# A stack of four graph layers: norms of the last layer moved to ScalarE, tile 0 weighed first, late flips spread, two more rows turned by VectorE

## The chip, the cores and the metric

The program runs on one core of a Trainium2 chip. The metric is the device time of one execution in microseconds. TensorE multiplies and transposes (by a product with the identity), VectorE, ScalarE and GpSimd work element by element, SyncE issues the DMAs. Each engine works through its own list of instructions in order and waits at semaphores for the others.

## The reference

There are 8 graphs (batches) of 2048 nodes with 64 features, and one weighted adjacency matrix of 2048x2048 for each, in float32. Four layers follow one another, each with a residual and a norm over the features without gain (`ln`):

```
ln(x)    = (x - mean(x)) / sqrt(var(x) + 1e-5)
layer 0:  K = 0.5*(adj + adj^T) * sigmoid(U @ U^T);  d = rsqrt(max(rowsum(K), 1e-12))
          x = ln(x + w_scale * (d K d) @ x)
layer 1:  h = relu(adj @ (h @ W + b)) three times (widths 128, 128, 128), then h @ Wout + bout, times the mask
          x = ln(x + h)
layer 2:  x = ln(x + ((adj @ x) / columnsum(adj)) @ W_neighbors + x @ W_self + bias)
layer 3:  A = adj + I;  r = rowsum(A)^-0.5
          x = ln(x + relu(r A r @ (x @ W_l3)))
```

## The kernel before

The matrix is cut into T = 16 rows of 128 (row I is 128x2048). All of adj^T lies in SBUF as `adjT` (128 x 16 x 2048), because every product reads it as the moving operand. Batches run one after the other; within a batch the layers follow in the reference's order.

*Filling adjT.* Each row of the next batch is loaded to SBUF and transposed into its column block of adjT. There are two ways. A row is **flipped**: TensorE transposes its 16 blocks through PSUM banks 4 to 7 in two halves (`flip_row`), and ScalarE copies each half to adjT (`keep_row`); flip n waits for the copy of flip n-1 (`adjT_ready`). Or it is **turned**: its DMA re-orders it in 32x32 blocks (`load_turned`, four DMAs with small packets) and VectorE transposes it in place of TensorE (`turn_row`). Rows 0 to 5 are turned straight from such loads, rows 6 and 7 (`RELAID`) are first re-ordered into a DRAM buffer (`relay`) during layer 1 and later loaded from there. The order of the rows is `T_ORDER` = 0..11, 15, 14, 13, 12; four slots of `rows` hold all but rows 4 (`EXTRA`) and 5 (`SPLIT`), so row 8's load waits for row 2 to be gone, row 15's for row 8, and so on. Column blocks of adjT may be overwritten only when the product of layer 3 over them is done: there are four such products (groups g of four blocks), and `FLIP_AFTER` puts flips between their matmuls. For rows 6 to 15 only a part is transposed at this time (`LEFT`: 4 or 8 blocks are left out).

*Late flips.* The 18 quads of blocks left out (`LATE`) are flipped in layer 0, between the tiles, by TensorE (`flip_late`) and copied by ScalarE (`keep_late`). `LATE_AT[i]` = (between, behind) says how many at tile i: so many between the logits of the two halves, and so many behind the products. Before, that is 0, 5, 3, 2, 2, 2, 2, 1, 1 for tiles 0 to 8. Tile 8's addition waits for 16 of them (`late_ready`, in both `add_row`), tile 12's for all 18. A row's late quads also gate the load of the row that takes its slot (`load_K`).

*Layer 0*, in 16 tiles i with J = 15 - i. VectorE and GpSimd add row J of adj and row J of adjT (`add_row`: GpSimd columns 0 to 1023 at L1291, VectorE 1024 to 2047 at L990, `add_columns`). TensorE makes the logits of half h in PSUM (`logits`, L515), ScalarE their sigmoid there (L788), VectorE multiplies sum and sigmoid and sums the row (`weigh`, L1014, one for each half). GpSimd takes the power -0.5 of the degree (L1275), ScalarE scales the features (L808), TensorE multiplies (L575). VectorE's list per tile is weigh(i,0), weigh(i,1), the degree (L1053), add_row(i+1).

*The end of layer 3 and the start of the next batch.* For each group g of four row blocks: TensorE's product ends, ScalarE copies it (`keep_agg`, L833), TensorE multiplies by a small matrix (`post_L3`, L565), VectorE scales it (L1253), adds the residual with the relu into the buffer `yv` (L1255), takes statistics (L972, L975) and adds epsilon (L977); GpSimd takes the power (L1275, `norm`); VectorE normalises to `xb` (L983, four instructions of 128x64), and SyncE stores it. VectorE's list in this stretch is: turn rows 0 to 3, 6 and 7; group 0 with row 4 between variance and normalising; group 1 with row 5 there; group 2; `begin_first_tile` of the next batch (columns 1024 to 1535 of tile 0's sum, then weigh(0,0)); group 3; then in the next `batch` the rest of tile 0's sum, add_row(1), weigh(0,1), degree, weigh(1,0) and so on. GpSimd's list: powers of groups 0 to 2, its add of tile 0, power of group 3, and its add of tile 1, which waits until all of the norms are done (`x_ready`). ScalarE's: copies of rows 8, 9 and the copy of product 2, of rows 10, 11, sigmoid (0,0), product 3, then rows 15, 14, 13, 12 and sigmoid (0,1). SyncE stores all four groups before the first load for layer 0.

## Time and profile before

| | |
|---|---|
| median of 3 executions | 2332.92 us (2332.76 to 2336.24) |
| the profiled execution | 2329.95 us |
| its span | 2328.2 us |
| TensorE busy | 2155.7 us, 93% |
| VectorE busy | 1885.6 us, 81% |
| ScalarE busy | 1300.1 us, 56% |
| GpSimd busy | 735.7 us, 32% |
| DMA | 239.88 MB, 103 GB/s over the span |

The span runs from the first instruction to the last in the profile. In the rows PE is TensorE, DVE VectorE, ACT ScalarE, POOL GpSimd and SP SyncE; a q behind the engine is its queue, where it issues DMAs. A row of a timeline has the start in us, the duration in us, engine, line, operation, what is written<-read by the program's names, shapes, how many instructions were merged, and in brackets the engine's idle time before it and what ended it. A row of groups has busy us and the mean ns of one, then the idle us before and what ended most of it. Busy shares are averages over stages with different limits, and an engine's idle time costs only where it lies on the chain.

### The profile page before, as it was taken

How to read it: one execution, taken by the hardware profiler on the slowest of the kernel's cores; microseconds unless marked ns; L12 is line 12 of the kernel's file. 1: busy time of each engine (PE TensorE's matmuls, PEld its weight loads, DVE VectorE, ACT ScalarE, POOL GpSimd, SP SyncE). 2: the span in 40 equal slices, each digit the busy share in tenths (PEclk: the TensorE clock that was granted, in tenths of full speed). 3: DMA queues.
4: the chain of work that ended last, by engine and by line, in shares of the span. 5: the costliest groups of instructions: out<-in, count | busy, mean ns of one | idle time of the engine just before them, and what ended most of it. 6: DMA issues, size and time to landing. Idle time of an engine off the chain costs nothing.

```text
span 2328.2 us, 30232 instructions
## 1 busy us (share of the span) xinstructions
PE 2155.7 (93%) x10473; PEld 1214.9 (52%) x10520; DVE 1885.6 (81%) x3883; ACT 1300.1 (56%) x1642; POOL 735.7 (32%) x601
## 2 busy tenths in 40 slices
PE   6899988999889998899988999889998899988998
PEld 5258542584426844268442684427744277432863
DVE  2999689995899958999589895898858888699874
ACT  6677246771477715767057661667616675166750
POOL 1800338003370034700356003650036401373022
PEclk9999999999999999999999999999999999999999
DMA  7620565206652066420764207632176222661000
GB/s 272 229 37 1 91 211 178 37 1 100 219 161 37 1 107 232 141 37 1 131 229 121 37 5 145 236 95 37 16 159 235 70 37 33 167 231 32 1 1 10
DMA packets 567531, 239.88 MB, mean 103 GB/s; under 512 B 539990, under 2 KB 540884, under 8 KB 553428
## 3 DMA queue, kind: packets, MB, share of 16 engines
q1 hardware_dynamic: 567380, 237.95, 39.6%
q8 instruction: 85, 1.39, 0.2%
q14 instruction: 66, 0.54, 0.1%
HBM read 233.57 MB, written 18.87 MB: 108 GB/s over the span
## 4 chain that ended last, share of the span: by engine, by line
PE 60%; DVE 26%; issue 6%; POOL 3%; ACT 2%; DMA 2%; POOLq 0%; DVEq 0%
PE ps L539 20%; DVE work L1014 11%; PE ps L551 10%; PE ps L553 10%; PE ps L552 10%; DVE work L990 6%; DVE adjT L1005 3%; PE ps L655 3%; PE ps L565 2%; POOL rstd L1275 2%; DMA rows<-in_adj 2%; PE ps L643 1%; PE ps L575 1%; DVE xa L983 1%; PE ps L501 1%
## 5 line engine op out<-in xcount | busy, mean ns | idle before, releaser
L1146 DVE TENSOR_TENSOR adj_lo<-adjT,adj_hi 128x1024 fp32r<-128x1024 f32 x512 | 614.1, 1223 | 70.7 <-PE ps L553 35.9
L859 ACT ACTIVATE adj_hi<-adjT 128x1024 fp32r<-128x1024 f32 x512 | 541.0, 1060 | 171.4 <-PE ps L553 171.4
L1275 POOL TENSOR_TENSOR rstd<-var,neghalf 128x4 f32<-128x4 f32 (+1 forms) x136 | 139.6, 1027 | 1437.7 <-DVE var L977 1350.1
L551 PE MATMUL ps<-adj_hi,msg_hi 128*128 128x512 f32 x1024 | 408.8, 399 | 1.0
L553 PE MATMUL ps<-adj_hi,msg_lo 128*128 128x512 f32 x1024 | 399.1, 390 | 0.0
L552 PE MATMUL ps<-adj_lo,msg_hi 128*128 128x512 f32 x1024 | 398.9, 390 | 0.0
L788 ACT ACTIVATE ps<-ps 128x1024 f32<-128x1024 f32 x256 | 259.1, 1015 | 165.4 <-PE ps L515 165.3
L1014 DVE SCALAR_TENSOR_TENSOR work<-ps,work 128x1024 f32<-128x1024 f32 x256 | 305.8, 1222 | 25.4 <-ACT ps L788 18.1
L1291 POOL TENSOR_TENSOR work<-rows,adjT 128x1024 f32<-128x1024 f32 x128 | 305.6, 2387 | 51.4 <-DMA rows<-in_adj 43.3
L833 ACT ACTIVATE work<-ps 128x512 f32<-128x512 f32 x96 | 57.2, 596 | 472.2 <-PE ps L539 409.4
L575 PE MATMUL ps<-work,xs 128*64 128x512 f32 x1024 | 260.3, 610 | 8.9 <-ACT xs L808 8.9
L539 PE MATMUL ps<-adjT,xo 128*64 128x512 f32 x1024 | 236.5, 619 | 19.6 <-DVE xo L1104 19.6
L515 PE MATMUL ps<-umov,ustat 128*128 128x512 bf16 x465 | 148.0, 396 | 99.4 <-DVE work L1014 87.3
L539 PE MATMUL ps<-adjT,work 128*64 128x512 f32 x1024 | 232.3, 597 | 0.0
L539 PE MATMUL ps<-adjT,xa 128*64 128x512 f32 x1024 | 230.3, 597 | 1.4 <-DVE xa L983 1.4
L551 PEld LDWEIGHTS ps<-adj_hi,msg_hi 128*128 128x128 f32 x1024 | 192.5, 188 | 45.5 <-issue 6.0
L553 PEld LDWEIGHTS ps<-adj_hi,msg_lo 128*128 128x128 f32 x1024 | 192.2, 188 | 40.8
L552 PEld LDWEIGHTS ps<-adj_lo,msg_hi 128*128 128x128 f32 x1024 | 192.6, 188 | 38.7 <-issue 1.9
L990 DVE TENSOR_TENSOR work<-rows,adjT 128x1024 f32<-128x1024 f32 (+1 forms) x136 | 173.6, 1281 | 37.1 <-DMA rows<-in_adj 32.9
L1275 POOL TENSOR_TENSOR dl<-deg,neghalf 128x1 f32<-128x1 f32 x128 | 174.8, 1366 | 58.9 <-DVE deg L1053 58.2
L539 PEld LDWEIGHTS ps<-adjT,xo 128*64 128x64 f32 x1024 | 74.0, 142 | 169.8 <-issue 145.6
L841 ACT ACTIVATE adj_hi<-adjT 128x2048 fp32r<-128x2048 f32 x80 | 152.8, 1910 | 2.3
(101 smaller groups left out, 2332.7 us busy)
## 6 DMA issues: line engine op xcount, KB each, us to landing
rows<-in_adj SPq DMA_DIRECT2D x108, 1024.0 KB, 4.9
rows<-in_adj SPq DMA_DIRECT2D x80, 512.0 KB, 5.7
rows<-in_adj SPq DMA_DIRECT2D x112, 256.0 KB, 4.6
relaid<-in_adj SPq DMA_DIRECT2D x56, 256.0 KB, 5.1
rows<-relaid SPq DMA_DIRECT2D x14, 768.0 KB, 4.3
work<-in_adj SPq DMA_DIRECT2D x28, 256.0 KB, 4.3
xa<-in_x SPq DMA_DIRECT2D x32, 128.0 KB, 2.5
half_sums<-work SPq DMA_DIRECT2D x256, 0.5 KB, 2.1
```

The source lines that it names most:

```text
L539: last = pe.matmul(ps[o * C:(o + 1) * C, bank, :], feats[:, k + o, :], adjT[:, k + o, g * GN:(g + 1) * GN], start=(k == 0), stop=(k + 2 == T))
L551: pe.matmul(ps[:, g, :], msg_hi[:, k, :], adj_hi[:, h, o, :], start=(k == 0), stop=False)
L552: pe.matmul(ps[:, g, :], msg_hi[:, k, :], adj_lo[:, l, o, :], start=False, stop=False)
L553: last = pe.matmul(ps[:, g, :], msg_lo[:, k, :], adj_hi[:, h, o, :], start=False, stop=(k + 1 == T))
L575: last = pe.matmul(ps[o * C:(o + 1) * C, half, :], xs[:, i % 2, :], work[:, WORK_OF[i % WORKS], g * GN:(g + 1) * GN], start=(i == 0), stop ...
L788: act.activation(ps[:, bank:bank + 2, :], ps[:, bank:bank + 2, :], ACT.Sigmoid).then_inc(sigmoid_done, 1)
L859: act.activation(adj_hi[:, n % HI_SLOTS, :, :], piece(n), ACT.Copy).then_inc(hi_ready, 1)
L990: return dve.tensor_add(work[:, WORK_OF[i % WORKS], lo:hi], rows[:, K_slot(J), lo:hi], adjT[:, J, lo:hi])
L1014: dve.scalar_tensor_tensor(part, ps[:, bank:bank + 2, :].rearrange("p a n -> p (a n)"), 0.5, part, ALU.mult, ALU.mult, accum_out=kpart[:, ...
L1146: dve.tensor_sub(adj_lo[:, n % LO_SLOTS, :, :], piece(n), adj_hi[:, n % HI_SLOTS, :, :].bitcast(fp32)).then_inc(lo_ready, 1)
L1275: pool.tensor_tensor(dst, base, neghalf[:, 0:cols], ALU.pow).then_inc(done, 1)
L1291: pool.tensor_add(work[:, WORK_OF[i % WORKS], 0:POOL_COLS], rows[:, K_slot(J), 0:POOL_COLS], adjT[:, J, 0:POOL_COLS]).then_inc(pool_added, 1)
```

## The change

- `RELAID` is rows 6 to 9: rows 8 and 9 are re-ordered in DRAM as well, loaded from there and turned by VectorE, behind the variance of group 0 and once product 2 is done; their flips and copies are gone.
- `LATE_AT` gives 2 late quads in tile 0 (behind), 2 in each of tiles 1 to 7 (one between, one behind), 1 in tiles 8 and 9.
- VectorE no longer normalises in layer 3. It adds the residual in place in `xb`, takes the variance (`variance_L3`), and after the power computes -mean*rstd (`shift_L3`, one instruction of 128x4); ScalarE normalises with scale and bias (`norm_L3`, four activations of 128x64). In ScalarE's list groups 0 and 1 stand behind the copies of rows 10 and 11 and ahead of sigmoid (0,0), group 2 ahead of the copies of rows 15, 14, 13, 12, and group 3 in the next batch's tile 10 (`LAST_NORM_AT`); in the last batch all stand at the end.
- VectorE's list: weigh(0,1), its degree and group 3's shift now stand ahead of add_row(1).
- GpSimd's add of tile 1 no longer waits for the norms; it stands in `begin_first_tile`, ahead of group 3's power, and waits for VectorE's first part of tile 0 (`first_added`) and for row 15's copy.
- SyncE stores group 3 of a batch behind the next batch's loads for layer 0.

```
-    RELAID = [SPLIT + 1, SPLIT + 2]
+    RELAID = [*range(SPLIT + 1, SPLIT + 5)]
...
-    LATE_AT = [(0, 0), (2, 3), (1, 2)] + [(1, 1)] * 4 + [(1, 0)] * 2 + [(0, 0)] * (T - 9)
+    LATE_AT = [(0, 2)] + [(1, 1)] * 7 + [(1, 0)] * 2 + [(0, 0)] * (T - 10)
...
+    LAST_NORM_AT = 10
-    FLIP_AFTER = {(2, 14): (8, 10), (3, 2): (10, 11), (3, 6): (11, 12)}
+    FLIP_AFTER = {(3, 2): (10, 11), (3, 6): (11, 12)}
...
+                def norm_L3(b, g):
+                    act.wait_ge(shift_ready, b * NG + (g + 1))
+                    for t in range(g * G, (g + 1) * G):
+                        last = act.activation(xb[:, t, :], xb[:, t, :], ACT.Identity, bias=shift[:, t:t + 1],
+                                              scale=rstd[:, t:t + 1])
+                    last.then_inc(x_ready, 1)
...
+                    if g == NG - 1 and not is_last:
+                        for n in range(FIRST, FIRST + 2):
+                            keep_row(b + 1, n)
+                        norm_L3(b, 0)
+                        for n in range(FIRST + 2, FIRST_BARE):
+                            keep_row(b + 1, n)
+                        norm_L3(b, 1)
+                        sigmoid(b + 1, 0, 0)
...
+                norm_L3(b, 2)
+                if is_last:
+                    norm_L3(b, NG - 1)
+                else:
                     for n in range(FIRST_BARE, NT):
                         keep_row(b + 1, n)
...
-                add_row(1)
                 for i in range(T):
...
                     dve.tensor_scalar(deg[:, J:J + 1], kpart[:, J, 0:1], kpart[:, J, 1:2], DEG_EPS,
                                       ALU.add, ALU.max).then_inc(deg_ready, 1)
-                    if i >= 1 and i + 1 < T:
+                    if b and i == 0:
+                        shift_L3(b - 1, NG - 1)
+                    if i + 1 < T:
                         add_row(i + 1)
...
                     sum_L3(b, g, result, seen, grp)
-                    variance(yv[g % 2])
+                    variance_L3(g)
+                    if g == 0 and not is_last:
+                        dve.wait_ge(acc_done, b * ACC_ALL + (ACC_L3 + 3))
+                        for I in RELAID[2:4]:
+                            turn_row(b + 1, I)
                     if g < 2 and not is_last:
                         turn_row(b + 1, (EXTRA, SPLIT)[g])
-                    normalise(b, X_L3, g, xb, yv)
+                    if g < NG - 1 or is_last:
+                        shift_L3(b, g)
...
+            def shift_L3(b, g):
+                lo, hi = g * G, (g + 1) * G
+                dve.wait_ge(rstd_ready, b * X_ALL + (X_L3 + g + 1))
+                dve.scalar_tensor_tensor(shift[:, lo:hi], moments[:, lo:hi, 0], -1.0, rstd[:, lo:hi],
+                                         ALU.mult, ALU.mult).then_inc(shift_ready, 1)
...
                 add_row(b, 0)
+                pool.wait_ge(first_added, b + 1)
+                pool.wait_ge(adjT_ready, b * N1 + 2 * (NT - SLOTS + 1))
+                add_row(b, 1)
...
-                pool.wait_ge(adjT_ready, b * N1 + 2 * (NT - SLOTS + 1))
-                if b:
-                    pool.wait_ge(x_ready, b * X_ALL)
-                add_row(b, 1)
```

## Rows read from the trace of the kernel before

**Rows 1.** The page: the chain by engine, and a costliest group.

```profile
PE 60%; DVE 26%; issue 6%; POOL 3%; ACT 2%; DMA 2%; POOLq 0%; DVEq 0%
...
L515 PE MATMUL ps<-umov,ustat 128*128 128x512 bf16 x465 | 148.0, 396 | 99.4 <-DVE work L1014 87.3
```

**Rows 2.** Timeline of VectorE, 880 to 924 us: start, duration, what, idle time before.

```profile
880.49 0.39 DVE L1253 TENSOR_TENSOR work<-ps,dinv 128x256 f32<-128x256 f32 x1
...
893.16 0.42 DVE L1253 TENSOR_TENSOR work<-ps,dinv 128x256 f32<-128x256 f32 x1 [0.51 <-PE ps L565]
...
896.42 3.01 DVE L983 TENSOR_SCALAR xb<-work,moments,rstd 128x64 f32<-128x64 f32 x4 [1.12 <-POOL rstd L1275]
...
906.12 3.36 DVE L990 TENSOR_TENSOR work<-rows,adjT 128x1024 f32<-128x1024 f32 x1
...
909.40 1.21 DVE L1014 SCALAR_TENSOR_TENSOR work<-ps,work 128x1024 f32<-128x1024 f32 x1
...
914.19 1.22 DVE L990 TENSOR_TENSOR work<-rows,adjT 128x1024 f32<-128x1024 f32 x1
...
923.98 1.22 DVE L990 TENSOR_TENSOR work<-rows,adjT 128x1024 f32<-128x1024 f32 x1
```

**Rows 3.** Timeline of TensorE in the same stretch.

```profile
874.37 5.37 PE L539 MATMUL ps<-adjT,work 128*64 128x512 f32 x24
...
882.43 1.09 PE L501 MATMUL ps<-ident,rows 128*128 128x128 f32 x8 [1.67 <-DMA rows<-in_adj]
...
901.93 0.81 PE L515 MATMUL ps<-umov,ustat 128*128 128x512 bf16 x3 [0.97 <-ACT adjT L780]
...
910.68 1.03 PE L515 MATMUL ps<-umov,ustat 128*128 128x512 bf16 x2 [7.06 <-DVE work L1014]
```

**Rows 4.** Timeline of ScalarE in the same stretch.

```profile
895.97 1.08 ACT L780 ACTIVATE adjT<-ps 128x512 f32<-128x512 f32 x2
...
899.16 1.08 ACT L780 ACTIVATE adjT<-ps 128x512 f32<-128x512 f32 x2 [0.32 <-PE ps L501]
...
900.57 1.08 ACT L780 ACTIVATE adjT<-ps 128x512 f32<-128x512 f32 x2 [0.32 <-PE ps L501]
...
902.35 1.93 ACT L788 ACTIVATE ps<-ps 128x1024 f32<-128x1024 f32 x2 [0.70 <-PE ps L515]
```

**Rows 5.** Timeline of GpSimd in the same stretch.

```profile
895.38 1.01 POOL L1275 TENSOR_TENSOR rstd<-var,neghalf 128x4 f32<-128x4 f32 x1 [4.78 <-DVE var L977]
...
896.35 2.36 POOL L1291 TENSOR_TENSOR work<-rows,adjT 128x1024 f32<-128x1024 f32 x1
```

**Rows 6.** Groups by line and shape, whole execution: busy us, mean ns | idle.

```profile
L998 DVE STREAM_TRANSPOSE adjT<-xo 128x1024 f32<-128x1024 f32 x7 | 8.7, 1238 | 0.0
...
L1167 DVE TENSOR_TENSOR invdeg<-tiny 128x16 f32<-128x16 f32 x8 | 1.4, 175 | 0.3
...
L1212 DVE TENSOR_TENSOR dinv<-dinv,tiny 128x16 f32<-128x16 f32 x8 | 2.8, 348 | 30.2 <-POOL dinv L1275 30.2
...
L808 ACT ACTIVATE xs<-xa,dl 128x64 f32<-128x64 f32 x128 | 43.6, 341 | 18.9 <-POOL dl L1275 18.9
...
L788 ACT ACT_TABLE_LOAD x1 | 1.3, 1283 | 0.0
```

**Rows 7.** Timeline of SyncE's DMA queue, 878.9 us; DMA issues from 865 to 900.

```profile
878.94 0.33 SPq L365 DMA_DIRECT2D rows<-in_adj  x1
...
rows<-in_adj SPq DMA_DIRECT2D x10, 512.0 KB, 5.1
```

**Rows 8.** Timelines of GpSimd, ScalarE and VectorE in tiles 6 to 8.

```profile
937.06 2.37 POOL L1291 TENSOR_TENSOR work<-rows,adjT 128x1024 f32<-128x1024 f32 x1
...
934.68 0.60 ACT L794 ACTIVATE adjT<-ps 128x512 f32<-128x512 f32 x1 [0.56 <-PE ps L532]
...
939.25 1.25 DVE L990 TENSOR_TENSOR work<-rows,adjT 128x1024 f32<-128x1024 f32 x1
```

**Rows 9.** Timeline of VectorE in batch 0, tile 4.

```profile
65.55 1.22 DVE L990 TENSOR_TENSOR work<-rows,adjT 128x1024 f32<-128x1024 f32 x1
```

More of the change, by code:

```diff
@@ L149, in adjacency_stack_kernel @@
         rstd = sb("rstd", [P, T])
+        shift = var
         xs = sb("xs", [P, 2, C])
@@ L235, in adjacency_stack_kernel @@
         rstd_ready = sem("rstd_ready")
+        shift_ready = sem("shift_ready")
+        first_added = sem("first_added")
         x_ready = sem("x_ready")
@@ L435, in batch @@
                     load_K(b, J)
+                if b:
+                    store(b - 1, NG - 1)
                 if not last:
@@ L464, in batch @@
                     load_lefts(b + 1)
-                for g in range(NG):
+                for g in range(NG if last else NG - 1):
                     store(b, g)
@@ L823, in batch @@
                         unit += 1
+                    if b and i == LAST_NORM_AT:
+                        norm_L3(b - 1, NG - 1)
                 scale_features(T - 1)
@@ L910, in batch @@
                 for g in range(NG):
-                    if not is_last:
-                        for n in ((), (), range(FIRST, SLOTS * 2), range(SLOTS * 2, FIRST_BARE))[g]:
+                    if g == NG - 1 and not is_last:
+                        for n in range(FIRST, FIRST + 2):
                             keep_row(b + 1, n)
-                        if g == NG - 1:
-                            sigmoid(b + 1, 0, 0)
+                        norm_L3(b, 0)
[3 more added lines that the diff above has]
+                        sigmoid(b + 1, 0, 0)
                     if g >= 2:
@@ L918, in batch @@
                     keep_agg(ACC_L3, g, g % 3)
-                if not is_last:
+                if is_last:
+                    norm_L3(b, 0)
+                    norm_L3(b, 1)
+                norm_L3(b, 2)
+                if is_last:
+                    norm_L3(b, NG - 1)
+                else:
                     for n in range(FIRST_BARE, NT):
@@ L1022, in begin_first_tile @@
                 dve.wait_ge(adjT_ready, b * N1 + 2 * (NT - SLOTS))
-                add_columns(0, POOL_COLS, (T - SLOTS) * P)
+                add_columns(0, POOL_COLS, (T - SLOTS) * P).then_inc(first_added, 1)
                 dve.wait_ge(pool_added, b * T + 1)
@@ L1228, in batch @@
                     dve.wait_ge(acc_done, b * ACC_ALL + (ACC_L3 + 2))
-                    for I in RELAID:
+                    for I in RELAID[0:2]:
                         turn_row(b + 1, I)
@@ L1234, in batch, with variance_L3 @@
                     sum_L3(b, g, result, seen, grp)
-                    variance(yv[g % 2])
+                    variance_L3(g)
[3 more added lines that the diff above has]
+                            turn_row(b + 1, I)
                     if g < 2 and not is_last:
                         turn_row(b + 1, (EXTRA, SPLIT)[g])
-                    normalise(b, X_L3, g, xb, yv)
+                    if g < NG - 1 or is_last:
+                        shift_L3(b, g)
+            def variance_L3(g):
+                lo, hi = g * G, (g + 1) * G
+                for t in range(lo, hi):
+                    last = dve.bn_stats(stats[:, t, :], xb[:, t, :])
+                link(last)
+                for t in range(lo, hi):
+                    last = dve.bn_aggr(moments[:, t, :], stats[:, t, :])
+                link(last)
+                dve.tensor_scalar(var[:, lo:hi], moments[:, lo:hi, 1], LN_EPS, None, ALU.add).then_inc(var_ready, 1)
+            def shift_L3(b, g):
+                lo, hi = g * G, (g + 1) * G
+                dve.wait_ge(rstd_ready, b * X_ALL + (X_L3 + g + 1))
+                dve.scalar_tensor_tensor(shift[:, lo:hi], moments[:, lo:hi, 0], -1.0, rstd[:, lo:hi],
+                                         ALU.mult, ALU.mult).then_inc(shift_ready, 1)
             def sum_L1(b, g, result, seen):
@@ L1254, in sum_L3 @@
                 seen(X_L3, g)
-                link(dve.scalar_tensor_tensor(yv[g % 2], yv[g % 2], 0.0, xb[:, g * G:(g + 1) * G, :], ALU.max, ALU.add))
+                mine = xb[:, g * G:(g + 1) * G, :]
+                link(dve.scalar_tensor_tensor(mine, yv[g % 2], 0.0, mine, ALU.max, ALU.add))
             dve.wait_ge(u_flipped, 2 * NG)
@@ L1364, in batch @@
                         begin_first_tile(b + 1)
-                    norm(X_L3, g)
+                    pool.wait_ge(var_ready, b * X_ALL + (X_L3 + g + 1))
+                    power(rstd[:, g * G:(g + 1) * G], var[:, g * G:(g + 1) * G], G, rstd_ready)
             pool.wait_ge(u_split, 1)
```

## Prediction

> **What bounds the kernel now.** First the page. The chain that ended last is TensorE for 60% and VectorE for 26% [rows 1]; VectorE's part is the first layer, where a tile is added and weighed. The matmuls of the logits (L515) sat idle for 99.4 us, 87.3 of it until a weighing of VectorE [rows 1]. Then the timelines of one change of batch (from the third to the fourth; it occurs 7 times, once for each batch but the last, as the count of L998 in [rows 6] shows), engine by engine. I call tile i of the next batch A(i) for VectorE's add_row and W(i,h) for its two weighings.
>
> The reader is to see three things there. TensorE's logits behind the last flips end at 902.7, two late flips follow, and then it stands idle for 7.06 us until 910.68 [rows 3]. ScalarE is done with the flips' copies at 901.65 and with both sigmoids at 904.28 [rows 4], so the second half of tile 0 could be weighed from 904.3 on. VectorE comes to it only at 909.40 [rows 2]: it is held by the norm of group 2 for 3.01 us instead of 1 (GpSimd's A(0) started 0.07 us ahead of it [rows 5]), by the norm of group 3, and by A(1), which stands ahead of W(0,1) and takes 3.36 us instead of 1.22, since GpSimd's part of tile 1 runs at the same time. After that A(2) starts at 914.19 and A(4) at 923.98: 9.79 us for two tiles, where the loop later takes 3.82 a tile (A(8) at 939.25 in [rows 8] is four tiles and 15.27 us after A(4)); the excess of 2.15 us is waits for sigmoids behind the five late flips crowded into tile 1 and three into tile 2. From A(4) on VectorE is full and anything later moves one for one. So A(4) is the mark: what it gains, the batch gains.
>
> **The change, part by part, in the times of this stretch.** The sum is made against this execution's own 2329.95 us (span 2328.2); the median of the three runs is 2332.92, so 2.97 is added by carrying the difference over.
>
> *Rows 8 and 9 turned by VectorE.* TensorE loses two flips (1.09 each) and the 1.67 us wait for row 9 ahead of 882.43 [rows 3]; the third product still ends at 879.74, so the fourth's first eight matmuls, 1.9 us, end at 881.5. What is late next is row 10: issued at 878.94, 5.1 us to landing [rows 7], so its flip starts at 884.1, not 885.3. From there TensorE is some 1.3 us ahead, and the post-product of group 2 ends at 891.7. VectorE gains two transposes of 128x1024, 1.2 us each by L998 [rows 6]. It runs the sum and variance of group 0 from 880.5 to 882.6 as before (2.2 us, as from 893.16 to the power at 895.38, [rows 2, 5]), then rows 8 and 9 to 884.9, the extra row to 887.2, group 1 to 889.4, the split row to 891.6, group 2 from 891.75 to 893.9. Before, group 2 began at 893.16: 1.4 us gained. The two transposes are paid by the 1.7 us for which VectorE waited there and by the norm that left. The larger relay (8 more DMAs of 256 KB, ahead of the loads of rows 1, 2 and 0) falls in the two wide products, where DMA stands nearly still: 0. Row 15's load now waits for row 8 to be turned (883.8 instead of 880.8), but the loads queue behind one another until some 886 anyhow, and nobody needs it before 894: 0.
>
> *Norms on ScalarE.* There are four norms a batch, one for each group. VectorE loses 4 x 0.98 us and gains four shifts on 128x4 (0.17 each, like its smallest operations). But shift and norm of group 2 stand in ScalarE's queue ahead of the copies of rows 15, 14, 13 and 12, and behind the copies are the flips, the logits, sigmoid (0,1) and the whole next batch. GpSimd's power of group 2 ends at 894.95, and GpSimd goes straight on to A(0), 2.36 us, to 897.3. The shift has two SBUF inputs. The nearest row is L1212: 128x16 with two SBUF inputs takes 348 ns beside a GpSimd add, when L1167, of the same kind and size, takes 175 with no add beside it [rows 6]; and A(1) of 906.12 and the norm of 896.42 both ended with the GpSimd add beside them [rows 2, 5]. Bounds for the shift: 0.17 (it slips by) to 2.5 us (it waits the add out). I take 2.5. The norm on ScalarE: four activations of 128x64 at 0.34 with 0.1 overlap, as L808 [rows 6]: 1.06, bounds 0.8 to 1.4. So the first copy starts at 898.5 instead of 895.97; the four rows take 1.41 each once they are limited by the exchange of banks (899.16 to 900.57, [rows 4]), and end at 903.8 (901.65 before). Logits 904.1, sigmoid (0,1) 904.5 to 905.5. This part by itself costs 2.1 us of the chain, hidden before by VectorE's own queue.
>
> By the Trainium skill, "SBUF — State Buffer", section "SBUF: two separate sides", VectorE's operation with two SBUF inputs and a GpSimd operation that reads SBUF share a port pair as an exclusive lock, and the second fully blocks. The rows of L1212, L983 and L990 agree; by that rule the shift takes the 2.5 us that I take from rows, and without it the sum would be the second rival's.
>
> *Tile 0 weighed first.* VectorE: shift 2 to 897.5, its part of tile 0 to 898.2, W(0,0) to 899.3, group 3's sum. GpSimd's A(1) now runs ahead of the power, from row 15's copy at 899.7 to 902.0, and holds group 3's second operation, so the variance ends at 904.1, the rest of tile 0 at 904.7. Still ahead of the sigmoid: covered by 0.8 us. W(0,1) then starts at 905.5 instead of 909.40. Behind it come the sum of the halves, shift 3 (0.17) and A(1), which meets no GpSimd add any more: 907.1 to 908.35 (bounds 1.22 and, were GpSimd's A(1) still running, 3.36). W(1,0) 908.4, W(1,1) 909.55, A(2) at 911.0 instead of 914.19.
>
> *Late flips spread, tiles 1 to 4.* With two a tile, as in tiles 3 to 6 before, sigmoids (1,1) and (2,0) end at 908.9 and 911.1, ahead of W(1,1) and W(2,0). So the tiles take 3.82 at once: A(4) at 911.0 + 7.65 = 918.65 against 923.98. Gain 5.3 us at each of 7 changes, 37.1 us. Bounds 3.2 (the waits of 2.15 stay) to 7.6 (the shift slips by, the copies end 2.3 us earlier, and VectorE's own queue puts W(0,1) at 903.25).
>
> *Late flips spread, tile 8.* Here the change gives back. A(8), on both engines, waits for 16 late blocks. Before, the counts per tile are 5, 3, 2, 2, 2, 2: the 16th is flipped behind tile 6 and copied at 934.68 to 935.28; GpSimd's A(8) starts at 937.06, VectorE's at 939.25 and ends at 940.50, and W(8,0) follows at once [rows 8]. After it they are 2, 2, 2, 2, 2, 2, 2, 2: the 16th is the second of tile 7, one period of 3.82 later: copied 938.5 to 939.1. GpSimd's A(8) is held until 939.14, and VectorE's A(8) is wanted at 939.25: and two such adds don't run side by side (A(1) at 906.12, [rows 2]). One after the other they take 2.36 + 1.22, so W(8,0) starts at 942.75: 2.2 us late, or 2.4 where VectorE is first. I take 2.3, in all 8 batches: 18.4 us. Nothing behind it has slack (VectorE is full), so it stays. Bounds 0 (the block comes before GpSimd is free at 937.06) to 2.6.
>
> *The rest.* Batch 0 has no transition: there A(4) started at 65.55 [rows 9] behind waits of some 1.2 us for sigmoids; with A(1) moved behind W(0,1) the same rule gives 65.2: 0.4 gained. Norm 3 on ScalarE at tile 10 takes 1.06 us where the engine, without late flips, idles over 1 us before each first sigmoid, and the sigmoid is 0.9 ahead of its weighing: 0; without that cover 0.2 to 1 a batch. The store of group 3 goes behind the loads of the tiles and no longer holds them: 0. The end of the last batch changes one norm of 0.98 for a shift, a handover and a norm of 1.06, and saves group 2's norm ahead of group 3's sum: -0.2.
>
> Sum: -37.1 + 18.4 - 0.4 - 0.2 = -19.3 us. 2329.95 becomes 2310.6, and the median 2332.92 becomes 2313.6. Its own range: 4.3 to 6.3 us a change and 2.0 to 2.6 a batch, 2304 to 2323.
>
> **The rivals.** *No stall at tile 8.* If the 16th block is there in time, the 18.4 us don't fall due: 2332.9 - 37.7 = 2295.2. For it: only one block decides, and an engine order shifted by 2 us would do. Against: the same pair of positions can be read in tile 6, where the copy ends at 935.28, only 0.15 us ahead of where VectorE's A(7) stands (a period before 939.25).
>
> *The shift slips by.* Then 2.3 us more are gained at each change, 16 in all: 2297.5. For it: its operands are tiny, and a power of GpSimd holds nobody. Against: L1212 is as tiny and waited.
>
> *The sigmoids stay late.* Tile 0 is weighed sooner, but ScalarE, with the copies ending 2.1 us later, stays behind in tiles 1 to 3: the 2.15 us remain, and another 0.5 falls on the chain. Gain 2.65 a change, 18.6, against 18.4 of tile 8: 2332. For it: ScalarE's second sigmoid of a tile ends 0.1 to 0.3 us ahead of its weighing, a thin cover.
>
> *Slower: the tables.* The norm's function (Identity) has its table apart from the sigmoid's. A load takes 1.28 us, and before there were two in all [rows 6]. Then one falls ahead of the norms, one ahead of sigmoid (0,1), both in the chain of copies, and two around the norm at tile 10, where 3.6 us of work meet 2.0 of slack: 2.56 + 1.6 = 4.2 us a change. The net gain is 5.3 less 2.6 of tile 8 (18.4/7), so it turns at 2.7, and with 4.2 it is 10 us slower: 2343. For it: Identity with a bias runs nowhere before. Against: Copy and Relu alternate with the sigmoid without a load. The same turning point holds for anything else ahead of row 15's copy.
>
> By the Trainium skill, "ScalarE: Activation LUTs", section "Table sets: the hidden batching unit", cheap functions, identity among them, are in every set, which speaks against this rival; the trace has no Identity to confirm it.
>
> **How the numbers follow.** The sum 48%, no stall 13%, the slipping shift 16%, late sigmoids 13%, the slower case 10%. Faster by over 0.2% (4.7 us, about what a measurement of this kernel tells from no change): 47 + 13 + 16 and 4 of the late sigmoids, 80%. Within it: 6 (5 of the late sigmoids and 1). Slower: 4 + 10 = 14. The range is 2290 to 2328: it holds the sum and the two faster rivals singly, and leaves out those two together (2279), half the late sigmoids and the tables.
>
> **What would show it.** Right: 7 gaps of TensorE before the logits of tile 1 shrink from 7 us to under 3; W(0,1) starts within 0.3 us of sigmoid (0,1)'s end; shift 2 ends with GpSimd's A(0); A(1) on VectorE takes 1.2 us; at tile 8 of every batch, batch 0 too, GpSimd's add waits for a late copy and VectorE's add takes some 3.4 us. Wrong: copies of row 15 that start by 896.5 in this stretch, an A(8) of 1.25 us, waits of VectorE for sigmoids in tiles 1 to 3, or more than two table loads.

## The result

The changed kernel takes 2352.4 us (median of 5 runs, 2345.52 to 2353.97); the kernel before, timed beside it, 2332.92 (2332.76 to 2338.64, 5 runs). The ratio is 1.0070, 95% interval 1.0053 to 1.0087: the change makes the kernel 0.7% slower, where 0.8% faster was forecast. The profiled spans are 2352.2 and 2328.2 us, 24.0 apart.

The page of the changed kernel: the chain by engine, the granted clock in 40 slices, and the logits' matmuls, which answer to [rows 1].

```profile
PE 68%; DVE 20%; issue 5%; ACT 3%; POOL 3%; DMA 2%; POOLq 0%; DVEq 0%; ACTq 0%
...
PEclk9999989999899998999989999899999999999999
...
L521 PE MATMUL ps<-umov,ustat 128*128 128x512 bf16 x465 | 148.7, 394 | 71.5 <-DVE work L1039 45.9
```

TensorE's share of the chain rose from 60% to 68%, VectorE's fell from 26% to 20%. The clock row was all nines before and has five eights now. The logits wait less than before (71.5 us, 45.9 of it for a weighing, against 99.4 and 87.3). So the wait at which the change aimed did shrink, and the time was lost somewhere else.

The same change of batch as in the prediction starts 10.20 us later here (the first turned row at 878.56, at 868.36 before). Counted from that instant, in us (W(0,1) and A(4) are the prediction's names for a weighing and an addition of VectorE):

| | before | forecast | measured |
|---|---|---|---|
| flip of row 10 | 16.96 | 15.7 | 15.73 |
| VectorE's sum of group 2 | 24.80 | 23.4 | 26.74 |
| ScalarE's copy of row 15 | 27.61 | 30.1 | 33.68 |
| last copy ends | 33.29 | 35.4 | 40.64 |
| W(0,1) | 41.04 | 37.1 | 42.45 |
| A(4) | 55.62 | 50.3 | 56.42 |

The forecast is right to 0.03 us at the flip of row 10 and 3.3 us off at the next mark. TensorE's timeline answers to [rows 3]; start, duration, what, idle time before.

```profile
894.29 1.83 PE L507 MATMUL ps<-ident,rows 128*128 128x128 f32 x8 [2.63 <-DMA rows<-in_adj]
...
895.92 1.81 PE L571 MATMUL ps<-wks,work 128*128 128x64 f32 x8
...
897.66 3.68 PE L545 MATMUL ps<-adjT,work 128*64 128x512 f32 x8
...
901.27 1.09 PE L507 MATMUL ps<-ident,rows 128*128 128x128 f32 x8
...
907.50 1.09 PE L507 MATMUL ps<-ident,rows 128*128 128x128 f32 x8
...
912.95 5.61 PE L507 MATMUL ps<-ident,rows 128*128 128x128 f32 x24 [3.46 <-ACT adjT L786]
```

Eight transposes take 1.09 us at 901.27 and 1.83 at 894.29, behind 2.63 us of waiting for row 10's DMA. The post-product behind them takes 1.81 (1.10 elsewhere), the eight matmuls of 897.66 take 3.68 instead of 1.94: together 3.2 us lost. Then the same again: 3.46 us idle for ScalarE's copy, and three flips in 5.61 us. The windows of the changed kernel show why; the columns are busy time and count of the five engine rows, then the granted clock (PEclk), the DMA share and GB/s.

```profile
887.00:894.00 7.00, 4.66 (x22) 1.29 (x18) 6.86 (x16) 0.60 (x1) 1.02 (x1) 1.00 0.79 260
...
894.00:902.00 8.00, 7.71 (x31) 4.75 (x32) 7.42 (x16) 1.23 (x3) 1.01 (x1) 0.57 0.77 282
...
902.00:909.00 7.00, 6.95 (x43) 3.61 (x42) 2.66 (x14) 5.29 (x12) 1.47 (x2) 1.00 0.76 233
...
913.00:919.00 6.00, 5.57 (x24) 4.49 (x24) 2.71 (x10) 3.67 (x7) 3.38 (x2) 0.55 0.11 25
```

The clock is 1.00 up to the idle time, 0.57 over the 8 us behind it (0.5 is 1.2 GHz of 2.4), 1.00 again, and 0.55 from 913 to 919 us, where the three flips stand. I call a stretch at half clock a dip. In the kernel before, TensorE idled 1.67 us ahead of its flip of row 9 [rows 3] and the clock over the 8 us behind it was 1.00. Behind its idle time of 7.06 us the clock was 0.60:

```profile
883.00:891.00 8.00, 8.00 (x51) 4.26 (x51) 6.18 (x18) 3.26 (x6) 1.71 (x2) 1.00 0.87 332
...
911.00:917.00 6.00, 5.78 (x24) 3.93 (x24) 3.83 (x7) 4.29 (x7) 5.49 (x4) 0.60 0.43 135
```

VectorE, for [rows 2], and ScalarE, for [rows 4]:

```profile
905.30 0.42 DVE L1301 TENSOR_TENSOR work<-ps,dinv 128x256 f32<-128x256 f32 x1 [3.08 <-PE ps L571]
...
908.57 2.29 DVE L1285 SCALAR_TENSOR_TENSOR var<-moments,rstd 128x4 f32<-128x4 f32 x1 [1.12 <-POOL rstd L1324]
...
921.01 1.22 DVE L1039 SCALAR_TENSOR_TENSOR work<-ps,work 128x1024 f32<-128x1024 f32 x1 [1.08 <-ACT ps L794]
...
922.48 1.22 DVE L1015 TENSOR_TENSOR work<-rows,adjT 128x1024 f32<-128x1024 f32 x1
...
926.27 1.25 DVE L1015 TENSOR_TENSOR work<-rows,adjT 128x1024 f32<-128x1024 f32 x1
...
932.26 1.23 DVE L1039 SCALAR_TENSOR_TENSOR work<-ps,work 128x1024 f32<-128x1024 f32 x1 [0.91 <-ACT ps L794]
...
934.98 1.22 DVE L1015 TENSOR_TENSOR work<-rows,adjT 128x1024 f32<-128x1024 f32 x1
```

```profile
910.90 1.43 ACT L810 ACTIVATE xb<-xb,var,rstd 128x64 f32<-128x64 f32 x4 [2.63 <-DVE var L1285]
...
912.24 1.05 ACT L786 ACTIVATE adjT<-ps 128x512 f32<-128x512 f32 x2
...
914.08 0.60 ACT L786 ACTIVATE adjT<-ps 128x512 f32<-128x512 f32 x1 [0.79 <-PE ps L507]
...
918.60 0.60 ACT L786 ACTIVATE adjT<-ps 128x512 f32<-128x512 f32 x1 [0.20 <-PE ps L507]
...
919.90 1.01 ACT L794 ACTIVATE ps<-ps 128x1024 f32<-128x1024 f32 x1 [0.70 <-PE ps L521]
```

VectorE waits 3.08 us for group 2's late post-product. Its shift at 908.57 takes 2.29 us, the norm behind it 1.43, and row 15's copy starts at 912.24. The copies end at 919.20, the sigmoid at 920.91, and W(0,1) starts 0.1 behind it: ScalarE's chain, which TensorE's slow flips stretch, now sets the next batch's start. Tile 3 has a wait of 0.91 us for a sigmoid; its interval, from one tile's degree to the next, is 1.06 us longer than the others, and without that A(4) would stand 0.3 us ahead of before.

At tile 8 VectorE, GpSimd and TensorE do this (for [rows 8]):

```profile
950.26 1.21 DVE L1015 TENSOR_TENSOR work<-rows,adjT 128x1024 f32<-128x1024 f32 x1
...
953.77 1.22 DVE L1039 SCALAR_TENSOR_TENSOR work<-ps,work 128x1024 f32<-128x1024 f32 x1 [2.30 <-POOL work L1340]
```

```profile
950.53 3.15 POOL L1340 TENSOR_TENSOR work<-rows,adjT 128x1024 f32<-128x1024 f32 x1 [2.45 <-ACT adjT L800]
```

```profile
955.06 0.61 PE L521 MATMUL ps<-umov,ustat 128*128 128x512 bf16 x2 [2.44 <-DVE work L1039]
...
957.17 2.99 PE L581 MATMUL ps<-work,xs 128*64 128x512 f32 x8
```

GpSimd waited 2.45 us for the 16th late quad, VectorE got its addition in first (950.26), GpSimd's add ended at 953.68, and W(8,0) had waited 2.30 us. TensorE idled 2.44 us for it, and eight matmuls behind that take 2.99 instead of 1.94: here too the clock fell, and in six of the eight batches the interval to tile 10's degree is 0.7 to 0.9 us longer than 3.82, by a late sigmoid; in the other two TensorE has no dip behind tile 8.

Over the whole span the 24.0 us split like this, by the starts of the degrees: the 8 loops over the tiles 16.7 us longer, the stretches between them 8.0, the start 0.9 shorter, the end 0.2 longer.

### The profile page after: what moved, and what is told of

It is laid out like the page before. It is cut to its first block, busy times and chain, and to the rows that moved or that the text cites. A ratio compares the mean times of both kernels' runs of the same rounds, so it can differ in the third digit from the quotient of the medians.

```text
span 2352.2 us, 30058 instructions
## 1 busy us (share of the span) xinstructions
PE 2177.2 (93%) x10361; PEld 1222.8 (52%) x10408; DVE 1867.2 (79%) x3801; ACT 1328.9 (56%) x1742; POOL 741.9 (32%) x601
## 3 DMA queue, kind: packets, MB, share of 16 engines
q1 hardware_dynamic: 682964, 252.63, 43.5%
## 4 chain that ended last, share of the span: by engine, by line
PE 68%; DVE 20%; issue 5%; ACT 3%; POOL 3%; DMA 2%; POOLq 0%; DVEq 0%; ACTq 0%
PE ps L545 19%; PE ps L557 9%; PE ps L559 9%; PE ps L558 9%; DVE work L1039 6%; PE ps L581 6%; DVE adjT L1030 4%; PE ps L507 3%; PE ps L521 3%; DVE work L1015 3%; PE ps L661 2%; PE ps L571 2%; PE ps L538 2%; POOL rstd L1324 2%; DMA rows<-in_adj 1%
## 5 line engine op out<-in xcount | busy, mean ns | idle before, releaser
L1340 POOL TENSOR_TENSOR work<-rows,adjT 128x1024 f32<-128x1024 f32 x128 | 310.7, 2427 | 78.0 <-DMA rows<-in_adj 42.4
L581 PE MATMUL ps<-work,xs 128*64 128x512 f32 x1024 | 267.7, 629 | 9.0 <-ACT xs L822 9.0
L545 PE MATMUL ps<-adjT,work 128*64 128x512 f32 x1024 | 242.1, 621 | 0.0
L521 PE MATMUL ps<-umov,ustat 128*128 128x512 bf16 x465 | 148.7, 394 | 71.5 <-DVE work L1039 45.9
L1015 DVE TENSOR_TENSOR work<-rows,adjT 128x1024 f32<-128x1024 f32 (+1 forms) x136 | 159.7, 1175 | 59.2 <-DMA rows<-in_adj 32.0
```

Source lines behind the costliest of these rows:

```text
L545: last = pe.matmul(ps[o * C:(o + 1) * C, bank, :], feats[:, k + o, :], adjT[:, k + o, g * GN:(g + 1) * GN], start=(k == 0), stop=(k + 2 == T))
L581: last = pe.matmul(ps[o * C:(o + 1) * C, half, :], xs[:, i % 2, :], work[:, WORK_OF[i % WORKS], g * GN:(g + 1) * GN], start=(i == 0), stop ...
L1015: return dve.tensor_add(work[:, WORK_OF[i % WORKS], lo:hi], rows[:, K_slot(J), lo:hi], adjT[:, J, lo:hi])
L1340: pool.tensor_add(work[:, WORK_OF[i % WORKS], 0:POOL_COLS], rows[:, K_slot(J), 0:POOL_COLS], adjT[:, J, 0:POOL_COLS]).then_inc(pool_added, 1)
```

## The experiments

Every kernel was timed beside the kernel before; the ratio is to that. The changed kernel's own ratio, 1.0070, comes from a session of its own, so a gain over it, (1.0070 - ratio) x 2333 us, is uncertain by 5 to 7 us. "The change takes" so many us gives the time from the first turned row to the first degree of the next batch: 41.3 to 42.9 us in the kernel before (mean 42.1), 43.2 to 44.1 in the changed kernel (mean 43.6; forecast 38.4). All edits are to the changed kernel.

### The 16th late quad back in tile 6

```
-    LATE_AT = [(0, 2)] + [(1, 1)] * 7 + [(1, 0)] * 2 + [(0, 0)] * (T - 10)
+    LATE_AT = [(0, 2)] + [(1, 2)] * 2 + [(1, 1)] * 4 + [(1, 0)] * 2 + [(0, 0)] * (T - 9)
```

> The changed kernel with three late quads in tiles 1 and 2 instead of two, so that the 16th is copied in tile 6, as before. Theory 1 (tile 8's additions wait for the 16th quad, 2.2 us in each of 8 batches): interval from degree 7 to degree 8 falls from 6.05 to 3.82 us in every batch, time 2352.4 - 17.8 = 2334.6 us. Rival (the interval has another cause, or the extra quads in tiles 1 and 2 hold the sigmoids up by as much): 2345 us or more, or 2352 if nothing moves. The waits in tiles 3 and 10 stay either way.

Measured: 2329.95 us, ratio 0.9974 (0.9962 to 0.9986), 22.4 us faster than the changed kernel. The interval from degree 7 to 8 is 3.82 again, with an addition and a weighing back to back:

```profile
936.02 1.33 DVE L1015 TENSOR_TENSOR work<-rows,adjT 128x1024 f32<-128x1024 f32 x1
...
937.38 1.22 DVE L1039 SCALAR_TENSOR_TENSOR work<-ps,work 128x1024 f32<-128x1024 f32 x1
```

The forecast of tile 8 holds. It gave 4.6 us more than expected, which is within the uncertainty; the trace shows that two waits went that were said to stay: tile 10's, in the six batches that had it, since TensorE no longer idles in tile 8, and all but 0.2 us of tile 3's, whose dip is gone. A loop over the tiles takes 57.55 us instead of 59.7 to 61.4. Two of the seven changes here have both dips only half as long, 3.4 us each instead of 6.8: they take 41.5 and 41.8 us, the other five 43.5 to 43.8, by the same program and behind idle times of the same size (2.4 to 3.0 us).

### The flips of rows 10 and 11 one step later

```
-    FLIP_AFTER = {(3, 2): (10, 11), (3, 6): (11, 12)}
+    FLIP_AFTER = {(3, 6): (10, 11), (3, 10): (11, 12)}
```

> The changed kernel with the flips of rows 10 and 11 one step later among the matmuls of the fourth product (after k = 6 and k = 10 instead of 2 and 6), so that row 10 has landed when TensorE comes to it. Theory 1 (TensorE's 2.63 us of idleness is followed by a granted clock of half, and that costs some 3.3 us at each change of batch): no idle time before row 10's flip, the eight matmuls after it take 1.9 us instead of 3.7, clock 1.0 there, time 2352.4 - 7 x 3.3 = 2329 us, or down to 2320 if later dips of the clock go too. Rival (the clock is not on the chain, only VectorE's queue): within 5 us of 2352.

Measured: 2336.04 us, ratio 0.9992 (0.9981 to 1.0003), 18 us faster, 7 us short of the 2329 expected. No idle time stands ahead of the flip and the clock behind it is full; the change falls to 40.07 us, 3.5 less. But TensorE now idles 2.0 to 2.1 us later, ahead of the last post-product, and a dip of 10.2 us begins there in six of the seven changes (in the other one of 6.8 us, 3 us later). The loops over the tiles take 4.8 us more in all. This edit removes the wait as well as the dip, so it doesn't tell the two apart; the next two do.

### The idle time filled with useless work

```
+            def filler(bank, count):
+                for _ in range(count):
+                    pe.transpose(ps[:, bank, 0:P], ident[:, :], ident[:, :])
...
+                            if (g, k) == (3, 2):
+                                filler(6, 20)
                             for n in range(*FLIP_AFTER[g, k]):
...
                         post_L3(NG - 1)
+                        if not is_last:
+                            filler(0, 24)
```

> The changed kernel with useless transposes on TensorE (their result is never read) in its two idle stretches: 20 ahead of row 10's flip (2.6 us, as long as the wait for its DMA), 24 behind the last group's post-product (3.1 us, the wait for ScalarE's copy of row 15). No wait is removed and nothing can start earlier by them. Theory 1 (half clock after idleness): both stretches behind them run at clock 1.0, flips of rows 14 to 12 come every 1.41 us, gain 3.3 + 1.3 and up to 0.9 in tile 3 at each of 7 changes: 2313 to 2320 us. Rival (the waits themselves, not the clock): 2352 or slower.

Measured: 2315.5 us, ratio 0.9908 (0.9891 to 0.9926), 38 us faster. TensorE's timeline and one window of this kernel:

```profile
877.88 2.40 PE L496 MATMUL ps<-ident 128*128 128x128 f32 x20
...
880.12 1.09 PE L512 MATMUL ps<-ident,rows 128*128 128x128 f32 x8
...
881.99 1.94 PE L550 MATMUL ps<-adjT,work 128*64 128x512 f32 x8
...
891.92 2.79 PE L496 MATMUL ps<-ident 128*128 128x128 f32 x24
...
895.56 1.06 PE L512 MATMUL ps<-ident,rows 128*128 128x128 f32 x8 [0.84 <-ACT adjT L795]
...
898.37 1.06 PE L512 MATMUL ps<-ident,rows 128*128 128x128 f32 x8 [0.34 <-ACT adjT L795]
```

```profile
880.00:888.00 8.00, 7.95 (x52) 4.71 (x51) 7.86 (x19) 3.48 (x8) 1.20 (x2) 1.00 0.89 305
```

The clock is 1.00 where the changed kernel had 0.57, and the matmuls take 1.94. No change of batch has a dip ahead of its first degree. The change takes 38.3 to 39.0 us; the forecast had 38.4. The ratio makes 2311 us of the 2332.92 before, and the forecast was 2313.6. That it comes so close is in part luck: the waits at tile 10, some 5 us in all, were not forecast, and neither was that the stretches from the last degree to the first turned row are together 4.9 us shorter than before. One reservation: in the stretch shown row 10's flip came 15.27 us behind the first turned row, 0.46 less than in the changed kernel, and that part is the DMA's, not the clock's.

The first filling alone:

> The changed kernel with the first of the two fillings alone: 20 useless transposes ahead of row 10's flip, where TensorE otherwise idles 2.63 us for its DMA. The second idle stretch (3.46 us for ScalarE's copy of row 15) stays. Theory 1 (each idle stretch brings its own half clock, the first costs some 3.3 us a change and the second some 1.7): the matmuls behind row 10's flip run at clock 1.0, the flips of rows 14 to 12 at 0.5, from the first turned row to the first degree 43.5 - 3.3 = 40.2 us, time 2352.4 - 23 = 2329 us. Rival (the second dip follows from the first alone): 38.6 us and 2315, as with both fillings.

Measured: 2329.13 us, ratio 0.9974 (0.9964 to 0.9984), 22.4 us faster; the change takes 39.2 to 40.4 us. So the first filling is worth 22 of the 38 us. The second dip stays in all seven changes, so it doesn't follow from the first alone, but in four of them it lasts 3.4 us.

### Rows 8 and 9 flipped by TensorE again

```
-    RELAID = [*range(SPLIT + 1, SPLIT + 5)]
+    RELAID = [SPLIT + 1, SPLIT + 2]
-    FLIP_AFTER = {(3, 2): (10, 11), (3, 6): (11, 12)}
+    FLIP_AFTER = {(2, 14): (8, 10), (3, 2): (10, 11), (3, 6): (11, 12)}
-                        for n in range(FIRST, FIRST + 2):
+                        for n in range(FIRST, FIRST + 4):
-                        for n in range(FIRST + 2, FIRST_BARE):
+                        for n in range(FIRST + 4, FIRST_BARE):
```

> The changed kernel with that one part undone: rows 8 and 9 are flipped by TensorE and copied by ScalarE as before, from a plain load; all else stays. Theory 1 (without the two flips TensorE reaches row 10 before its DMA and falls to half clock; with them it waits 1.67 us for row 9 only and keeps the clock): group 2's post-product ends some 2 us sooner, time 2352.4 - 7 x 1.9 = 2339 us, more if later dips go. Rival (turning them saves time as forecast, the loss is elsewhere): 2352 or slower, up to 2362.

Measured: 2343.0 us, ratio 1.0035 (1.0018 to 1.0052), 8 us faster, less than the 13 expected and within the uncertainty of them. The change takes 40.5 to 41.5 us in six of seven cases; the first dip is gone in those and stands, 3.4 us long, in the first, which takes 43.8 us. So this part of the change, as it was made, costs time, and within this kernel the cost goes with the dip.

### Only the late flips undone

```
-    LATE_AT = [(0, 2)] + [(1, 1)] * 7 + [(1, 0)] * 2 + [(0, 0)] * (T - 10)
+    LATE_AT = [(0, 0), (2, 3), (1, 2)] + [(1, 1)] * 4 + [(1, 0)] * 2 + [(0, 0)] * (T - 9)
```

> The changed kernel with only the late flips undone: again 0, 5, 3, 2, 2, 2, 2, 1, 1 a tile; order of tile 0, norms and turned rows stay. Theory 1 (spreading them saves the waits for sigmoids in tiles 1 to 3, some 2.1 us a change, and costs 2.2 at tile 8 and 0.7 at tile 10 in each batch): the intervals of degrees 7 to 8 and 9 to 10 are 3.82, those of 1 to 4 together some 2 us longer than 3.82 each; time 2352 - 8 x 2.9 + 7 x 2.1 = 2343 us. Rival (the spread saves nothing once tile 0 is weighed first): 2330 us, as with three quads in tiles 1 and 2.

Measured: 2331.37 us, ratio 0.9982 (0.9973 to 0.9992), 20.5 us faster. The rival holds. With five and three quads in tiles 1 and 2 the first intervals are 3.87, 3.88 and 4.24 us, with three and three 3.87, 3.83 and 4.02; a loop takes 57.8 against 57.55. So the waits of the kernel before (3.40, 5.29, 4.5) did not need the spreading to go. About half of them goes with the clock: in batch 0 of the kernel before the granted clock is 1.00 from 53 to 70 us and the second and third interval are 4.49 and 4.24; in the stretch of the prediction, behind the 7.06 us of idleness, they are 5.29 and 4.51. That idle time went with the new order of tile 0. Which part of the change took the rest away, no run shows.

### GpSimd's add behind the shift

```
                     if g == NG - 1 and not is_last:
+                        pool.wait_ge(shift_ready, b * NG + NG - 1)
                         begin_first_tile(b + 1)
```

> The changed kernel with one wait more on GpSimd: its add of tile 0 starts behind the shift of group 2. Theory 1 (VectorE's shift with two SBUF inputs can't run beside GpSimd's add and is held 2.1 us by it; behind it wait ScalarE's norm and all copies): the shift takes 0.12 to 0.17 us instead of 2.29, ScalarE's copy of row 15 starts 2.1 us earlier, TensorE's idle time ahead of row 14's flip falls from 3.46 to 1.4 us; with a full clock there another 1.3: 2352.4 - 7 x 3.4 = 2329 us, 2338 if the clock falls all the same. Rival (the shift is slow by itself, or the copies are not on the chain): the shift stays over 2 us, or it falls and the time stays within 4 us of 2352.

Measured: 2324.77 us, ratio 0.9956 (0.9941 to 0.9971), 27 us faster (23 expected). VectorE's shift, and TensorE's flips behind the copies:

```profile
898.42 0.16 DVE L1285 SCALAR_TENSOR_TENSOR var<-moments,rstd 128x4 f32<-128x4 f32 x1 [1.12 <-POOL rstd L1324]
...
898.52 0.69 DVE L1015 TENSOR_TENSOR work<-rows,adjT 128x512 f32<-128x512 f32 x1
```

```profile
900.67 1.06 PE L507 MATMUL ps<-ident,rows 128*128 128x128 f32 x8 [1.33 <-ACT adjT L786]
...
902.08 1.06 PE L507 MATMUL ps<-ident,rows 128*128 128x128 f32 x8 [0.34 <-ACT adjT L786]
```

The shift takes 0.16 us instead of 2.29, and TensorE idles 1.33 us instead of 3.46. In six of seven changes no dip follows there, though the first dip stays (3.4 us long in the change that takes 38.3 us); the change takes 38.3 to 40.5 us. A single wait added on the engine with slack is worth more than 1%.

### The norm of group 2 in the next batch too

```
-                    if b and i == LAST_NORM_AT:
-                        norm_L3(b - 1, NG - 1)
+                    if b and i in (LAST_NORM_AT, LAST_NORM_AT + 1):
+                        norm_L3(b - 1, NG - 2 + i - LAST_NORM_AT)
...
-                norm_L3(b, 2)
                 if is_last:
+                    norm_L3(b, 2)
                     norm_L3(b, NG - 1)
...
                 if b:
+                    store(b - 1, NG - 2)
                     store(b - 1, NG - 1)
...
-                for g in range(NG if last else NG - 1):
+                for g in range(NG if last else NG - 2):
```

> The changed kernel with the norm of group 2 also moved into the next batch, to tile 10, and group 3's to tile 11, their stores behind the loads of the tiles. Nothing of the norm then stands ahead of the copies of rows 15 to 12. Theory 1 (the norm and the shift ahead of it lengthen the chain of copies by 3.7 us and their idle time brings the second half clock): row 15 is copied as soon as flipped, W(0,1) starts some 5 us earlier at each change, and VectorE's own queue is next: 2352.4 - 7 x 5 = 2317 us. Rival (the chain at the change is VectorE's queue or the first dip of the clock alone): 2340 or more.

Measured: 2311.6 us, ratio 0.9906 (0.9886 to 0.9926), 38 us faster (35 expected). ScalarE's timeline:

```profile
888.45 2.75 ACT L811 ACTIVATE xb<-xb,var,rstd 128x64 f32<-128x64 f32 x8
...
893.70 1.08 ACT L787 ACTIVATE adjT<-ps 128x512 f32<-128x512 f32 x2
...
898.30 1.08 ACT L787 ACTIVATE adjT<-ps 128x512 f32<-128x512 f32 x2 [0.32 <-PE ps L508]
```

Row 15's copy starts 0.5 us behind product 3's (893.18), the last copy ends at 899.38, 35.5 us behind the first turned row (40.6 in the changed kernel). The change takes 36.7 to 39.0 us.

### The edits together

Three late quads in tiles 1 and 2, the later flips, GpSimd's add behind the shift:

> The changed kernel with three edits together: three late quads in tiles 1 and 2, the flips of rows 10 and 11 one step later, and GpSimd's add of tile 0 behind group 2's shift. No work is added. Theory 1 (tile 8 and 10: 2.9 us in 8 batches; the first dip of the clock 3.5 us and the shift 2.1 us in 7 changes, where the second dip may stay): 2352.4 - 23 - 24 - 15 = 2290 us, 2300 if the second dip stays. Rival (the edits free the same wait): 2312 or more.

Measured: 2294.58 us, ratio 0.9829 (0.9812 to 0.9845), 56 us faster than the changed kernel, between the two times expected. Three late quads, the later flips, the norms of groups 2 and 3 in the next batch:

> The changed kernel with three late quads in tiles 1 and 2, the flips of rows 10 and 11 one step later, and the norms of groups 2 and 3 in tiles 10 and 11 of the next batch. No work is added. Theory 1: tiles 8 and 10 no longer wait (2.9 us in 8 batches), the first dip of the clock is gone and nothing of the norm stands ahead of the copies; from the first turned row to the first degree 35 to 36 us instead of 43.5: 2352.4 - 23 - 56 = 2273 us, 2285 if a dip stays. Rival (VectorE's and GpSimd's own queues hold the change of batch at 37 us, as in the best batches with the norm moved alone): 2288 us or more.

Measured: 2278.94 us, ratio 0.9768 (0.9748 to 0.9788), again between the two times expected. The change takes 35.1 us in the one case where the clock never falls, 35.6 to 36.0 where it falls for 3.4 us (three cases) and 37.05 where it falls for 6.8 (three). And with the flips in their old place and 20 useless transposes (bank 6) ahead of row 10:

> As the kernel before it in this list, but row 10 is flipped at its old place with 20 useless transposes in the wait for its DMA (2.6 us, nothing starts earlier). Theory 1 (what the later flip saves is the clock, not the wait itself): within 0.4% of the other, 2273 to 2285 us. Rival (the wait itself counts): 2.6 us more at each change, 2291 us.

Measured: 2269.07 us, ratio 0.9727 (0.9702 to 0.9751), the best kernel of this study: 2.7% faster than the kernel before, and 4 us under the range expected. A window over one whole change of batch:

```profile
848.00:884.00 36.00, 33.27 (x200) 18.27 (x199) 34.08 (x68) 15.85 (x30) 10.26 (x9) 1.00 0.70 233
```

The clock is 1.00 throughout, and no other change of batch has a dip either; the change takes 35.2 to 35.8 us. Filling the wait does no worse than moving the flip out of it. Last, whether turning rows 8 and 9 on VectorE pays once the clock is kept; the edit is the late quads, the norms in the next batch, and rows 8 and 9 flipped, without filling:

> The best version so far (three late quads in tiles 1 and 2, norms of groups 2 and 3 in the next batch) without the filling and with rows 8 and 9 flipped by TensorE again. It asks whether turning them on VectorE pays once the clock is kept. Theory 1 (it pays: without the two flips and the wait for row 9 group 2's post-product ends 1.8 us sooner, if the clock stays up): this is 7 x 1.8 = 13 us slower than the best, 2282 us, ratio to before 0.978; the 1.67 us wait for row 9 leaves the clock up. Rival (VectorE's two transposes cost as much as TensorE's two flips save, VectorE being the bound of the change now): 2266 to 2272 us, ratio 0.972 to 0.974.

Measured: 2288.32 us, ratio 0.9798 (0.9785 to 0.9811), 17 us slower than the best, where 13 were expected. With its wait filled, turning the rows pays: the change takes 36.6 to 37.7 us here, some 1.5 more, which is 11 us in seven. The rest lies ahead of the turned rows: from the last degree to the first turned row 185.4 us or more here and 183.7 to 184.0 in five of seven there. A dip of 3.4 us or more stands in that stretch in all seven cases here and in two there. Whether the turned rows have to do with it, no run shows.

## Why the prediction was wrong

*The step that failed* is in "Rows 8 and 9 turned by VectorE". It had the idle time of TensorE ahead of row 10 (a flip at 884.1 for work that ends at 881.5: 2.6 us, measured 2.63) and went on with the durations of a full clock, "from there TensorE is some 1.3 us ahead". In fact the granted clock went to half for 6.8 us, and by group 2 the chain was 2 us behind the kernel before (26.74 against 24.80) instead of 1.4 ahead. No term of the sum and no rival held the clock, though the kernel before shows the effect: a 7.06 us idle time [rows 3], and 0.60 as the clock from 911 to 917 us, behind it. The step priced the 2.6 us as if idle time before a matmul cost only itself.

*The same omission, twice more.* The forecast itself made a longer idle time ahead of row 14's flip (row 14's flip waits for row 15's copy, put at 898.5 instead of 895.97, while TensorE was to be 1.3 us early), and "1.41 each" for the copies was taken from a full clock: measured 6.96 us for the four instead of 5.3. Of the 5.3 us by which W(0,1) missed the forecast, 3.3 came with the first dip and 1.7 in these copies. And at tile 8 it had W(8,0) 2.3 us late, but not TensorE's idling behind it and the dip that made tile 10 late. With both fillings in place the change took 38.3 to 39.0 us against the 38.4 of the forecast. Over the span the forecast missed by 43 us (24.0 slower for 19.3 faster): 36 in the seven changes, 4.2 at tile 3 in four batches, 4.6 at tile 10 in six; what is left is 2 us the other way.

*Terms that held.* Tile 8: 2.2 to 2.4 us forecast, 2.23 measured in each of 8 batches, and it went when the quad came earlier. VectorE's addition went first, not GpSimd's, and took 1.21 us. That was named as a sign of being wrong ("an A(8) of 1.25 us"), and the wait was there all the same, since GpSimd's add behind it ended last. The shift: 2.5 taken, 2.29 measured, 0.16 without the GpSimd add. The Trainium skill ("SBUF — State Buffer", section "SBUF: two separate sides") has the two engines share a port pair as an exclusive lock; the trace agrees with both values. W(0,1) 0.1 us behind its sigmoid and A(1) in 1.22 us (3.36 before) came as forecast, and TensorE's 7.06 us of idleness ahead of tile 1's logits is gone (no wait over 1.7 us is left there). VectorE's two transposes and the later load of row 15 held nobody up in the stretch shown.

*Terms mis-sized.* The norm on ScalarE: 1.06 us forecast from L808, 1.43 measured; an activation with scale and bias (L810) takes 0.43 us, L808's with a scale alone 0.34, and the overlap of 0.1 is as assumed. The 2.15 us a change of the late flips were put down to five and three of them crowded into two tiles. About half goes with the clock behind the 7.06 us of idleness, and with the flips crowded again only 0.5 us is left. Spreading five and three to three and three is worth 0.3 us a loop, and the step from three to two a tile brought the wait at tile 8. The small terms (batch 0, the end) are within 1 us.

*The rivals.* No stall at tile 8, and a shift that slips by: neither came. Late sigmoids in tiles 1 to 3: only in tile 3, by 1.06 us, and only in four of eight batches. The tables: no third load. These are two of ScalarE's groups in the changed kernel, the norm and the second of its two table loads (busy us, mean ns of one, idle before):

```profile
L810 ACT ACTIVATE xb<-xb,var,rstd 128x64 f32<-128x64 f32 x128 | 44.7, 430 | 19.1 <-DVE var L1285 19.1
...
L794 ACT ACT_TABLE_LOAD x1 | 1.3, 1283 | 0.0
```

The turning point named there (2.7 us more ahead of row 15's copy) was passed: that copy came 3.5 us later than forecast. But by that rule alone the kernel would be some 6 us slower, and the spans are 24.0 apart; the slower copies and the waits at tiles 3 and 10 made the rest. The cause wasn't among the rivals, and the range, which ended at 2328, had no room for it.

## What to carry to other kernels

When a change takes work off TensorE, look at what it will wait for next and at how long it will idle: beyond the wait itself the matmuls behind it may run at half clock, as here, and later work or useless transposes in the gap can be worth more than the work removed. Where a short operation of a busy engine collides with a long one of an engine with slack, as the shift did with GpSimd's add, let the long one wait for the short one. When a piece of work moves to a later tile, look for every instruction that waits for it or counts it, as tile 8's additions did.

## What was not expected of the hardware

Idle times of 2.12 to 3.50 us on TensorE ahead of row 10 (2.63 in the stretch shown) were followed by 6.8 us at half clock in all seven changes of batch (0.57 over 8 us in the window shown). In the kernel before, idle times of up to 2.25 us ahead of row 9 were not, in any of the seven. So the length of the idle time alone doesn't decide it: 2.12 us had a dip behind it and 2.25 had none. At tile 8 of the changed kernel the same 2.44 us had a dip of 3.4 us behind them in six batches and none in two. Behind idle times of 1.33 us in the kernel with the shift first, the clock stayed up in six of seven cases. What exactly decides stays open: the engine's load ahead of the gap differs too. Useless transposes in the gap kept the clock at 1.00. Eight float32 matmuls of 128x512 took 3.68 us at half clock and 1.94 at full, the transposes 1.83 and 1.09, so the loss goes with the work that happens to stand there. Four activations of 128x64 with scale and bias from SBUF took 1.43 us on ScalarE; four of the same shape took 0.98 on VectorE.
